# Reordering the head, the small-row pieces and the two dense-half edge rows of a graph layer followed by graph attention

## The edit

In the head, the loads of the four bias vectors and the matmuls that spread them are put behind the first group of hidden products, two runs of 14 `keep_busy` matmuls become one of 22, the first group no longer waits for the vectors, and the three first adjacency loads are issued one x group later. In the stream, the own items (4, 4) to (4, 6) and the two natural items of the dense rows move from behind the last product item to ahead of the last four; the own products, the minimum and the exponential of these items move with them. Own item (4, 7) stays behind.

```diff
@@ STREAM @@
+    def between(degrees, own):
+
+        return [item for pair in zip(degrees, own) for item in pair] + degrees[len(own):]
+
     STREAM = chunk("product", 0, range(GROUPS)) + chunk("own", DG, LARGE)
     STREAM += mixed(chunk("product", 1, range(GROUPS)), degrees_of(0)) + chunk("product", 3, LARGE)
-    STREAM += degrees_of(1) + chunk("product", 2, range(DG + 2)) + degrees_of(2)
-    STREAM += chunk("product", 2, range(DG + 2, GROUPS)) + mixed(chunk("product", 3, SMALL), degrees_of(3))
+    STREAM += between(degrees_of(1), chunk("own", DG, SMALL[0:2])) + chunk("product", 2, range(DG + 2))
+    STREAM += between(degrees_of(2), chunk("own", DG, SMALL[2:3]))
     NATURAL = [(0, 1), (1, 1), (2, 0), (2, 1), (3, 0), (3, 1)]
-    STREAM += chunk("own", DG, SMALL[:2]) + [("natural", i, h) for i, h in NATURAL[:QT]] + chunk("own", DG, SMALL[2:])
+    STREAM += chunk("product", 2, range(DG + 2, GROUPS)) + [("natural", i, h) for i, h in NATURAL[:QT]]
+    STREAM += mixed(chunk("product", 3, SMALL), degrees_of(3))
+    STREAM += chunk("own", DG, SMALL[3:])
     STREAM += degrees_of(DG) + [("natural", i, h) for i, h in NATURAL[QT:]]
-    INSIDE_AT = [STREAM.index(("degree", DG + 1, 2)), STREAM.index(("own", DG, DG + 1))]
+    INSIDE_AT = [STREAM.index(("degree", DG + 1, 2)), STREAM.index(("own", DG, GROUPS - 1))]
@@ SyncE, the loads @@
-            for i, v in enumerate((b0, bv, bq, bk)):
-                sp.dma_start(vrow[:, i, :], v[None, :]).then_inc(vectors_loaded, 16)
...
             for g in range(GROUPS):
                 sp.dma_start(xt_in(g), x_t[g]).then_inc(xt_loaded[g], 16)
-                if g in (2, 4, 6):
-                    first_chunk(g // 2 - 1)
+                if g == 0:
+                    for i, v in enumerate((b0, bv, bq, bk)):
+                        sp.dma_start(vrow[:, i, :], v[None, :]).then_inc(vectors_loaded, 16)
+                if g in (3, 5, 7):
+                    first_chunk((g - 3) // 2)
@@ TensorE @@
-            keep_busy(O_BANK, ident[:], ident[:], 14)
-
-            pe.wait_ge(vectors_loaded, 16 * 4)
...
-            last.then_inc(vectors_ps, 1)
-            keep_busy(O_BANK, ident[:], ident[:], 14)
+            keep_busy(O_BANK, ident[:], ident[:], 22)
 
             def hidden(g):
                 if g == 0:
                     pe.wait_ge(w0_split, 2)
-                    pe.wait_ge(vectors_ready, 1)
-                    pe.wait_ge(weights_products, 1)
...
-            for g in range(GROUPS):
+            def vector_products():
+
+                pe.wait_ge(vectors_loaded, 16 * 4)
+                pe.wait_ge(ones_ready, 1)
+                for i in range(2):
+                    nc.tensor.matmul(ps[:, 0, i * F:(i + 1) * F], ones[0:1, :], vrow[0:1, i, :], start=True, stop=True)
+                for j in range(2 * KT):
+                    last = nc.tensor.matmul(ps[:, 2, j:j + 1], vrow[0:1, 2 + j // KT, (j % KT) * P:(j % KT + 1) * P],
+                                            ones[0:1, 0:1], start=True, stop=True)
+                last.then_inc(vectors_ps, 1)
+            hidden(0)
+            vector_products()
+            for g in range(1, GROUPS):
                 hidden(g)
...
+                if k == 0:
+                    pe.wait_ge(vectors_ready, 1)
...
+                    if (r, g) == (2, 0):
+                        own_second(DG)
+                        own_second(DG + 1)
+                    if (r, g) == (2, DG + 2):
+                        own_second(DG + 2)
...
-                own_second(DG)
-                own_second(DG + 1)
+                own_second(DG + 3)
                 transpose_keys(DG - 1)
...
-                own_second(DG + 2)
-                own_second(DG + 3)
@@ ScalarE @@
             xt_hi(0)
+            xt_hi(1)
             act.wait_ge(vectors_ps, 1)
-            nc.scalar.copy(b0b[:], ps[:, 0, 0:F])
+            nc.scalar.copy(b0b[:], ps[:, 0, 0:F]).then_inc(b0_ready, 1)
             nc.scalar.copy(bvs[:], ps[:, 0, F:2 * F]).then_inc(vectors_ready, 1)
-            xt_hi(1)
...
+                    if item == ("degree", GROUPS - 1, 2):
+                        exp_outside(0)
+                        exp_outside(1)
...
                 keys_hi(DG - 1)
-                exp_outside(0)
-                exp_outside(1)
@@ VectorE @@
             xt_lo(0)
+            xt_lo(1)
             dve.wait_ge(vectors_ps, 1)
...
-            xt_lo(1)
-            dve.wait_ge(vectors_ready, 1)
+            dve.wait_ge(b0_ready, 1)
...
+                    elif kind == "natural" and r < QT:
+                        outside(n, r, *NATURAL[r])
...
-                    if item == ("own", DG, DG):
+                    if item == ("own", DG, GROUPS - 1):
                         degrees_counted(3)
                         invert_degrees(slice(3 * GT, 4 * GT))
                         layer0_residual(3)
-                    if item == ("own", DG, DG + 1):
                         dve.wait_ge(inside_loaded, 32 * QT)
                         for e in range(QT):
                             make_scores(2, e)
                         layer0_normalise(3)
-                        outside(NATURALS[0], 0, *NATURAL[0])
                         keys_lo(3)
-                        outside(NATURALS[1], 1, *NATURAL[1])
                         outside_large()
-                    if item == ("own", DG, DG + 2):
                         softmax_large()
```

More of the change, by code:

```diff
@@ L244, in gnn_then_graph_attention @@
         vectors_ps = sem("vectors_ps")
+        b0_ready = sem("b0_ready")
         vectors_ready = sem("vectors_ready")
```

## The program it belongs to

```python
def layer0(x, adj, W, b):
    A = (adj != 0).astype(x.dtype)
    hidden = x @ W + b
    deg = jnp.sum(A, axis=0)
    return A @ hidden / deg[:, None]

def layer1(x, adj, ptr, Wq, bq, Wk, bk, Wv, bv):
    graph_id = jnp.searchsorted(ptr, jnp.arange(n), side='right') - 1
    mask = graph_id[:, None] == graph_id[None, :]
    query, key, value = x @ Wq.T + bq, x @ Wk.T + bk, x @ Wv.T + bv
    a = jnp.where(mask, query @ key.T * scale, 0.0)
    scores = (a + adj + adj) * jnp.where(mask, 1.0, -1000000.0)
    softmax = jax.nn.softmax(scores, axis=-1) * mask
    return softmax @ value

x = layernorm(x + layer0(x, adj, W, b))
x = layernorm(x + layer1(x, adj, ptr, Wq, bq, Wk, bk, Wv, bv))
```

## Baseline

| | |
|---|---|
| median of 3 runs | 261.69 us (260.93 to 266.47) |
| profiled execution, its own time | 263.16 us |
| its span (slowest core) | 261.3 us; cores 255.6 to 261.3 us |
| PE busy | 235.2 us (90%), 1826 matmuls |
| DVE busy | 165.7 us (63%) |
| ACT busy | 148.0 us (57%) |
| POOL busy | 52.3 us (20%) |
| moved by DMA | 71.42 MB, mean 273 GB/s |
| chain that ended last | PE 59%, DVE 21%, ACT 7%, DMA 4%, POOL 4%, issue 3% |

### Profiler output for the unedited kernel

How to read it: one execution, slowest core, us unless ns; L and a number is a source line. 1 busy time by engine, 2 the same in 40 slices (tenths; PEclk the granted TensorE clock), 3 DMA queues, 4 the chain that set the end, 5 groups by cost and what they waited for, 6 DMA issues and landing times.

```text
span 261.3 us, 4696 instructions; the slowest of 8 cores (255.6 to 261.3 us)
## 1 busy us (share of the span) xinstructions
PE 235.2 (90%) x1826; PEld 229.0 (88%) x1826; DVE 165.7 (63%) x288; ACT 148.0 (57%) x377; POOL 52.3 (20%) x58
## 2 busy tenths in 40 slices
PE   7999969999999999999879999997987599979970
PEld 7999959999999999999779998896886599869960
DVE  2468894337541293333339886748669978998963
ACT  2456527933879467179786459252553348857610
POOL 1049999000000000000001210003006300560011
PEclk9999979999999999999979999999999589999997
DMA  5999989999999998999999999999999649910011
GB/s 149 276 319 322 311 285 310 322 330 347 330 341 330 345 330 268 308 329 332 345 352 330 317 337 326 345 344 334 322 253 329 213 124 334 301 46 3 1 43 48
DMA packets 14055, 71.42 MB, mean 273 GB/s; under 512 B 1350, under 2 KB 4426, under 8 KB 6986
## 3 DMA queue, kind: packets, MB, share of 16 engines
q1 hardware_dynamic: 14026, 71.05, 83.2%
HBM read 70.52 MB, written 0.52 MB: 272 GB/s over the span
## 4 chain that ended last, share of the span: by engine, by line
PE 59%; DVE 21%; ACT 7%; DMA 4%; POOL 4%; issue 3%; DVEq 0%; POOLq 0%; ACTq 0%
PE ps L658 31%; PE ps L590 11%; PE ps L597 7%; ACT counted_edges L985 5%; PE ps L674 4%; DMA raw<-in_adj_t 4%; DVE xk L1258 4%; DVE xk L1238 3%; DVE xstats L1241 2%; DVE at L1155 2%; DVE least L1221 2%; POOL hid L495 1%; DVE pT_lo L1279 1%; DVE xT_lo L1147 1%; PE ps L753 1%
## 5 line engine op out<-in xcount | busy, mean ns | idle before, releaser
L658 PE MATMUL ps<-hid,at 128*128 128x256 f32 x1024 | 126.1, 285 | 6.3 <-DVE at L1155 6.2
L658 PEld LDWEIGHTS ps<-hid,at 128*128 128x128 f32 x1024 | 124.8, 194 | 7.3 <-DVE at L1155 4.0
L1155 DVE TENSOR_SCALAR at<-raw 128x2048 fp32r<-128x2048 f32 x32 | 41.3, 1291 | 49.0 <-DMA raw<-in_adj_t 23.8
L985 ACT ACTIVATE counted_edges<-at 128x512 uint8<-128x512 f32 x72 | 44.6, 623 | 20.0 <-DVE at L1155 18.8
L985 ACT ACTIVATE counted_edges<-raw 128x512 uint8<-128x512 f32 x66 | 40.8, 619 | 22.7 <-DVE raw L1209 22.3
L532 POOL TENSOR_TENSOR rstd<-xmean,consts 128x4 f32<-128x4 f32 (+1 forms) x5 | 4.1, 818 | 165.9 <-DVE xmean L1244 165.9
L495 POOL TENSOR_TENSOR hid<-hsum,hid 128x512 fp32r<-128x512 f32 x16 | 28.3, 1806 | 15.2 <-ACT hid L953 15.2
L1209 DVE TENSOR_SCALAR raw<-raw 128x2048 f32<-128x2048 f32 (+1 forms) x17 | 20.3, 1192 | 9.0 <-DMA raw<-in_adj_t 8.8
L590 PE MATMUL ps<-w_hi,xT_hi 128*128 128x256 f32 x64 | 13.9, 301 | 3.1 <-DVE xT_lo L1147 3.1
L674 PE MATMUL ps<-hid,own_at 128*128 128x256 f32 x128 | 16.0, 284 | 0.0
L674 PEld LDWEIGHTS ps<-hid,own_at 128*128 128x128 f32 x128 | 15.6, 192 | 0.1
(11 more groups left out here) (189 smaller groups left out, 315.8 us busy)
## 6 DMA issues: line engine op xcount, KB each, us to landing
raw<-in_adj_t SPq DMA_DIRECT2D x49, 1024.0 KB, 12.6
raw<-in_adj_own SPq DMA_DIRECT2D x6, 1024.0 KB, 10.8
raw<-in_adj_t SPq DMA_DIRECT2D x6, 512.0 KB, 10.2
xk<-in_x_t SPq DMA_DIRECT2D x4, 512.0 KB, 7.0
xk<-in_x SPq DMA_DIRECT2D x4, 512.0 KB, 6.8
sc<-in_adj_own SPq DMA_DIRECT2D x4, 512.0 KB, 10.4
xt_spare<-in_x_t SPq DMA_DIRECT2D x3, 512.0 KB, 17.3
xt_last<-in_x_t SPq DMA_DIRECT2D x1, 512.0 KB, 22.9
```

The source lines that it names most:

```text
L658: last = nc.tensor.matmul(ps[:, bank + t // 2, (t % 2) * F:(t % 2 + 1) * F], at[:, k % AT, q, t * P:(t + 1) * P], hid[:, GT * g + q, half ...
L985: last = nc.scalar.activation(counted_edges[:, q, :], edges[:, q, :], ACT.Copy, accum_out=degp[:, GT * g + q, r:r + 1])
L1155: ts(at[:, k % AT], raw[:, n % RAW], 0.0, None, ALU.not_equal).then_inc(at_ready, 1)
```

## On the chip

Change in run time: +5.1%.

The changed kernel takes 275.53 us (median of 4 runs, 274.84 to 276.37), 1.051 times the kernel before (95% interval 1.047 to 1.056). The forecast was 264 us, 258.5 to 269. The medians are of all runs, the ratios only of runs that did not fall into a slower state in which some cores run longer at a lower clock.

The account below looks back on a forecast made before the run. Loads were taken to bound the kernel until the last product item (DMA 98% busy, 334 GB/s). 12.5 us more loading, less 7.5 us behind the product, 1.5 us of head and about 1 us of tail, gave 264 us, range 258.5 to 269.

Parts of the forecast that it names:

- 4 MB more are loaded ahead of the last product item: Stream ahead of the last product: own and natural items moved forward add about 12.5 us of loading at 334 GB/s.
- 1 to 2 us of head: Head: first hidden product starts at 9.45 us, not 12.1; of these 2.7 us the loads take over only 1 to 2.
- the landing of the item behind, at 190.5 us: End of the load-bound stretch: VectorE takes the item behind the last product as it lands, so loads set the pace.
- the return behind the product: After the last product: savings in norm steps, TensorE idle time and own products together give back 7.5 us.
- 4 us from the norm's four last steps on VectorE: Norm steps behind the last product: 5.55 us beside GpSimd's low parts, 1.4 us undisturbed; making those earlier returns 4 us.
- 2 us because TensorE's idle time ahead of the transposes would be shorter: Ahead of the transposes: shorter TensorE idle lets the 20 unused matmuls end about 2 us nearer to the product.
- 1 to 1.5 us from one own product fewer ahead of the transposed probabilities: Ahead of the transposed probabilities: TensorE has one own product fewer to do, giving 1 to 1.5 us.
- 1 us from the minimum passes out of the tail: Tail: VectorE's minimum passes are moved out of it, saving about 1 us.
- The strongest other side: Up to the last product: load queue has slack, TensorE moves it only 6 us, kernel ends near 257 us; no separate chance.

## Afterwards

### Why the prediction was wrong

**The main cause of the loss, forecast in kind: 4 MB more are loaded ahead of the last product item, in a stretch where the loads are the limit.** In the mean of the eight cores of one profiled run each, the last product ended 8.7 us later, and the span grew by 11.5 us. From 150 to 190 us the DMA engines of cores 0 and 3 were 95 to 98% busy before and 100% after, at 326 to 338 GB/s. The dose shows it. With the same new head, the last product ends at 193.0 us with none of the 4 MB ahead of it, at 198.6 us with the own items alone (2 MB), at 199.8 us with 2.5 MB, and at 203.4 us with all 4 MB: 5.6, 6.8 and 10.4 us for 2, 2.5 and 4 MB, 2.6 to 2.8 us for each MB. The run with 2.5 MB had the changed kernel's order and all its passes, and loaded only a quarter of the two natural items; it took 1.036 times the kernel before, the changed kernel 1.051. So for the natural items it is the bytes, not the passes of VectorE and ScalarE put among the products.

The own items brought 6 us of own products of TensorE along with their 2 MB, and no run took these apart. The traces do: behind the first two own items, 1.5 MB, VectorE waits for the load of the next product item (2, 0) on every core, before and after, so that TensorE's own products are not what holds it. Core 0, before and after, as one line each:

```profile
131.09 1.23 DVE L1155 TENSOR_SCALAR at<-raw 128x2048 fp32r<-128x2048 f32 x1 [1.46 <-DMA raw<-in_adj_t]
```

```profile
134.78 1.23 DVE L1167 TENSOR_SCALAR at<-raw 128x2048 fp32r<-128x2048 f32 x1 [1.65 <-DMA raw<-in_adj_t]
```

The Trainium skill, in "DMA: Bandwidth & Descriptors", section "Bandwidth", puts what the HBM gives one core at no more than about 358 GB/s. The 334 GB/s of core 0 before and the 338 GB/s of core 3 after lie just below it, whatever was put in the stretch; that it is this limit which they meet, no run here shows.

**The size of that term was a little too large.** The forecast took 12.5 us for the 4 MB, at 3.1 us for 1 MB, less 1 to 2 us of head. The runs show 10.4 us for the 4 MB and 1.6 us of head, 8.7 in all. Part of the difference is slack at the last step. The forecast took the landing of the item behind, at 190.5 us, as a sign that the last product waited for its own load, and it did not. On all eight cores of the kernel before, VectorE made the last product's 0/1 values without a wait for the load: right ahead of it stood its low parts of the keys, which had waited 1.97 us for ScalarE. The trace's own record of landings has this load in at 187.6 us in the mean before and at 197.8 us after, 10.2 us later, against 8.7 us for the product's end. Before, it lay there 1.7 us until VectorE took it up, and after 0.2 us. The head by itself gave a ratio of 0.996 (0.992 to 0.9998), about 1 us; it let the first hidden product of core 3 start at 8.40 us and not at 11.70 (the forecast's 12.1 us for core 0 is 11.90 in the trace), and of these 3.3 us half reached the last product.

**The step that failed is the return behind the product.** The forecast gave 7.5 us back there, and 1 us more in the tail. What came back was 1.3 us, and 4.1 us were lost on top. Term by term, as means of the cores:

- *4 us from the norm's four last steps on VectorE, "with the low parts made earlier".* The low parts of the rows, which GpSimd makes, were not made earlier. GpSimd's program has the power step of the last group, which needs that group's statistics, ahead of them, so they can only start when the norm steps do. I had read when ScalarE makes their input, and not the order of the engine that runs them. After the change the norm steps took 5.4 to 5.5 us on all eight cores. Before, they took 5.55 us on core 0, from which the 4 us were taken, but 3.45 to 3.47 us on five of the eight, 4.15 us in the mean, so that in the mean even a full return was worth 2.8 us. The stage from the residual's start to the transposes of the last keys grew by 0.7 us (9.5 to 10.2 us). With the low parts put ahead of that power step, the steps took 1.38 us on every core and the stage fell to 6.1 us.
- *2 us because TensorE's idle time ahead of the transposes would be shorter.* It was longer. The change ties the residual to own item (4, 7), whose load stands behind the last product's and behind 1.25 MB of other rows, so VectorE waited 5.04 us on core 3 for a load that the residual doesn't need, and in the mean the residual started 1.9 us behind its product, where it had been 0.1. TensorE idled 7.46 us ahead of the transposes (2.06 us before, on the same core), and the eight transposes and twenty unused matmuls behind the gap took 1.97 and 4.60 us, where they had taken 1.09 and 2.63. That core is the extreme: in the mean they took 5.8 us together, where it had been 4.8. The stage from the transposes to the scores of the last keys grew by 0.8 us (4.5 to 5.3 us).
- *1 to 1.5 us from one own product fewer ahead of the transposed probabilities.* Right: 8.0 us became 6.7.
- *1 us from the minimum passes out of the tail.* With the two natural items, their minimum and their exponential put back, the last stage took 1.8 us more than with them forward (44.9 against 43.1 us), so the move as such gives something of that kind. The last stage is nevertheless 0.8 us longer than before the change (43.1 against 42.3 us). What outweighs the gain there no run took apart.

The sum with the measured terms: +8.7, +1.8, +0.7, +0.8, -1.3, +0.8, that is +11.5 us of mean span; the forecast's own sum was +2.5 us. The forecast lay 2.3 us too high on the product and the head and 11.3 us too low on what follows them, so the return behind the product is more than the whole miss of 9.0 us.

**Most of the return was there to be had.** With GpSimd's low parts ahead of the power step and VectorE's residual ahead of the wait for the own item, two moves that change no work and no load, the changed kernel took 266.66 us, 1.020 times the kernel before (1.012 to 1.027), inside the forecast range. Against the kernel before, 5.6 of the 7.5 us came back between the residual and the transposed probabilities; the last stage was 1.3 us longer. This also rules out the order behind the product as the whole loss: with it mended beyond what the kernel before had, the kernel is still slower, because the last product still ends 8.9 us late.

**The strongest other side**, that the load queue has slack and TensorE sets the product's time, so that the kernel ends near 257 us, is refuted by the run with fewer bytes: taking 1.5 MB of loads away, and no work, moved the product by 3.6 us.

### What to carry to other kernels

Where loads are the limit up to some item, what is put ahead of that item costs most of its loading time (here 2.6 to 2.8 of 3.1 us for each MB); hiding it behind the engines' work needs loads that have room, so first look at the DMA share of the stretch that receives it and of the one that gives it. Before a gain "because X is done earlier" enters a sum, read the program order of the engine that does X: an input that is ready earlier gives nothing if a step that needs the late result stands ahead of X. And when a step is merged into the handling of another item, it takes over that item's wait: check that it needs it.

### What the runs showed of the hardware

- Four norm steps on 128x256 float32 tiles in VectorE took 1.38 us alone and 5.4 to 5.5 us when two subtractions of 128x1024 tiles by GpSimd had just begun. The first steps bear it all: the timeline of VectorE on core 3 of the changed kernel, cut at 215 us, shows that the first two of the four took 4.84 us, to 216.15 us, just past the end of GpSimd's pair at 216.0 us (211.24 + 4.76), and the other two ended at 216.8 us. One by one, the first step ended at 213.81 us, 0.15 us past GpSimd's first subtraction (213.66), and the second 0.15 us past its second: each subtraction held up one step.

```profile
211.31 4.84 DVE L1270 TENSOR_SCALAR xk<-xk,xmean,rstd 128x256 f32<-128x256 f32 x2 [0.20 <-POOL rstd L541]
```

  The Trainium skill, in "SBUF — State Buffer", section "SBUF: two separate sides", says that VectorE and GpSimd share a pair of ports which one instruction holds for its whole length, if VectorE's is in a mode that uses two ports or has two SBUF inputs, and that whichever starts second stands. The trace agrees on who stands: GpSimd began at 211.24 us, VectorE at 211.31 us, and it was VectorE that stood (5.49 against 1.38 us), while GpSimd's two passes took 4.76 us, no more than the 4.80 to 5.33 us that they took where they ran ahead of the norm steps. Which mode VectorE's steps ran in no row names.
- An idle stretch of TensorE was paid for again behind it, in the clock. On core 3, after 7.46 us idle, the eight transposes took 1.97 us and the twenty matmuls meant to fill a gap 4.60 us, at a mean granted clock of 0.71 in the stretch from 216 to 232 us, a mix of the two levels of 1.2 and 2.4 GHz. With the gap at 0.38 to 0.40 us on all eight cores the same took 1.09 and 2.63 to 2.64 us; core 0 had a granted clock of 1.00 (2.4 GHz throughout) from 200 to 216 us. On all eight cores of the changed kernel (6.60 to 8.11 us idle) the transposes took 1.97 us, and the twenty matmuls 3.13 to 4.60 us. The length of the gap alone does not decide it: in the kernel before, five cores idled 2.04 to 2.06 us, and the twenty matmuls took 2.63 or 2.64 us on three of them and 4.10 and 4.14 us on two. The stage from transposes to scores was 5.3 us in the changed kernel and 3.3 us with both orders mended.
- Near the limit a moved MB cost 2.6 to 2.8 us at the last product, somewhat less than the 3.1 us that it takes to load at 334 GB/s. Part of it was taken up by slack: the load moved by 10.2 us and the product by 8.7 us, because before the change VectorE, held up by its wait for ScalarE's keys, reached the last item 1.7 us after it had landed, and afterwards 0.2 us. Where the rest went, no run shows.
